# Two score masks written as bytes on GpSimd, score copies moved up, and the 64th score picked for two tiles at a time

## The diff under test

- The excess over the pivot leaves ACT. POOL writes it in its stead as one byte for each score, into the upper byte of a bf16 number whose lower byte stays zero: (score - pivot) times 2^100, which as a byte is 0 or 255. The mask of scores under the 64th is written the same way. The matrix that PE multiplies both masks with is half the identity.
- PE computes the score tiles of the next head inside the loop over `b_below` and `b_turn`, and ACT copies them there. The attend products follow in one run behind them.
- `b_least` is split: `b_next8` takes the 8 largest of one tile, and `b_least` picks the 64th score for two tiles at once. PE goes on with the next tile once `b_next8` is done.
- The copy of the head's values (`b_vh`) and of the log row move from DVE to POOL.
- DVE no longer waits for all four picks to be stored and logged before the next pivots.
- The final test for rows that need the slow path looks at two more columns.

Semaphores that were only renamed, in two other stages, are left out of the diff below.

```diff
--- before.py
+++ after.py
...
 MARK = -3.0e38
 MASKED = -1.0e30
-HUGE = 2.0 ** 126
+STEEP = 2.0 ** 100
+FLAT = 2.0 ** -60
...
         ones = sb("ones", [P, P])
         ones_bf = sb("ones_bf", [P, P], BF16)
-        raised = sb("raised", [P, P], BF16)
-        lowered = sb("lowered", [P, P], BF16)
+        halved = sb("halved", [P, P], BF16)
         blockmask = sb("blockmask", [P, P])
         headmask = sb("headmask", [P, HC])
...
         b_above = (w["qkvT"][:].rearrange("p a d -> p (a d)")[:, 0:SC].bitcast(BF16)
                    .rearrange("p (a n) -> p a n", a=2))
+        above_top = b_above.bitcast(U8).rearrange("p a (n c) -> p a n c", c=2)[:, :, :, 1]
+        unsel_top = b_unsel.bitcast(U8).rearrange("p a (n c) -> p a n c", c=2)[:, :, :, 1]
         b_dead = (sq[:, 0, :].bitcast(BF16),
                   w["qkvT"][:].rearrange("p a d -> p (a d)")[:, SC:SC + SC // 2].bitcast(BF16))
...
         b_vh = b.take(2, CTB * V1)
         b_oT = w["projT"][:].rearrange("p a d -> p (a d)")
-        b_skip = b.take(2, 9)
-        b_pick = b.take(2, 9)
+        b_skip = b.take(2, 2, 9)
+        b_pick = b.take(2, 2, 9)
         b_all = b.take(4, TB)
         b_den = b.take(TB)
...
             def b_below(i, j, k):
-                wait(pe, "b_least", i * 16 + (4 * j + k))
+                wait(pe, "b_next8", i * 16 + (4 * j + k))
                 for hh in range(2):
                     b_products(wide[1], j, k, hh, more=True)
                 pe.wait_ge(sem("b_above"), i * 16 + (4 * j + k + 1))
                 for hh in range(2):
-                    last = nc.tensor.matmul(wide[1][:, 512 * hh:512 * hh + 512], lowered[:],
+                    last = nc.tensor.matmul(wide[1][:, 512 * hh:512 * hh + 512], halved[:],
                                             b_above[:, k % 2, 512 * hh:512 * hh + 512], start=False, stop=True)
                 last.then_inc(sem("b_below"), 1)
...
                 n = 8 * j + kt
                 if kt == 0:
-                    pe.wait_ge(sem("b_unsel"), i * 16 + (4 * j + 4))
+                    pe.wait_ge(sem("b_unsel"), i * 20 + (5 * j + 4))
                     pe.wait_ge(sem("b_shiftT"), i * 4 + (j + 1))
                 wait(pe, "b_probs", i * 32 + (n - 1))
...
                 for k in range(TB):
                     last = nc.tensor.matmul(ps[:, k * P:(k + 1) * P], b_unsel[:, j % 2 * 4 + k, kt * P:(kt + 1) * P],
-                                            raised[:], start=False, stop=(k == TB - 1))
+                                            halved[:], start=False, stop=(k == TB - 1))
                 last.then_inc(sem("b_turned"), 1)
...
                         for kt in (2 * k, 2 * k + 1):
                             b_turn(*two, kt)
+                    if more and k >= 1:
+                        b_scores(*nxt, k - 1)
                 if one:
                     b_shifts(*one)
-                for k in range(TB):
-                    if more:
-                        b_scores(*nxt, k)
-                    if two:
-                        for kt in (2 * k, 2 * k + 1):
-                            b_attend(*two, kt)
+                if more:
+                    b_scores(*nxt, 3)
+                if two:
+                    for kt in range(CTB):
+                        b_attend(*two, kt)
             for k in range(TB):
...
                 act.wait_ge(sem("b_scores"), i * 16 + (4 * j + k + 1))
-                wait(act, "b_unsel", i * 16 + (4 * (j - 2) + k + 1))
+                wait(act, "b_unsel", i * 20 + (5 * (j - 2) + k + 1))
+                wait(act, "b_total", i * 16 + (4 * (j - 2) + k + 1))
                 nc.scalar.activation(b_x[:, j % 2 * 4 + k, :], wide[0][:], ACT.Copy).then_inc(sem("b_s_copied"), 1)
-            def b_excess(i, j, k):
+            def b_sign(i, j, k):
                 if k == 0:
                     act.wait_ge(sem("b_pivot"), i * 4 + (j + 1))
-                wait(act, "b_below", i * 16 + (4 * j + k - 1))
-                nc.scalar.activation(b_above[:, k % 2, :], b_x[:, j % 2 * 4 + k, :], ACT.Relu,
-                                     bias=b_npiv[:, j % 2, k:k + 1]).then_inc(sem("b_above"), 1)
-            def b_sign(i, j, k):
                 wait(act, "b_signs", i * 16 + (4 * j + k))
                 nc.scalar.activation(b_dead[0], b_x[:, j % 2 * 4 + k, :], ACT.Sign, bias=b_npiv[:, j % 2, k:k + 1],
...
                 for k in range(TB):
                     if one:
-                        if k == 0:
-                            b_excess(*one, 0)
-                        if k < 3:
-                            b_excess(*one, k + 1)
                         b_sign(*one, k)
-                        if k >= 1:
-                            b_total(*one, k - 1)
+                    if two:
+                        b_weights(*two, 2 * k)
+                    if one and k >= 1:
+                        b_total(*one, k - 1)
+                    if two:
+                        b_weights(*two, 2 * k + 1)
+                    if more and k >= 1:
+                        b_copy(*nxt, k - 1)
                     if three and k == 1:
                         b_out_row(*three)
-                    if two:
-                        for kt in (2 * k, 2 * k + 1):
-                            b_weights(*two, kt)
                 if one:
+                    b_total(*one, 3)
                     b_shift_row(*one)
-                    b_total(*one, 3)
                 if more:
-                    for k in range(TB):
-                        b_copy(*nxt, k)
+                    b_copy(*nxt, 3)
             for k in range(TB):
...
                 nc.gpsimd.tensor_scalar(w_raw[n], w_raw[n], -ROUND, 1.0, ALU.add, ALU.mult).then_inc(sem("w_whole"), 1)
-            def b_unsel_of(i, j, k):
+            def b_above_of(head, k):
+                j = head % 4
                 if k == 0:
-                    wait(pool, "b_turned", i * 32 + 8 * (j - 1))
-                pool.wait_ge(sem("b_least"), i * 16 + (4 * j + k + 1))
-                nc.gpsimd.tensor_scalar(b_unsel[:, j % 2 * 4 + k, :], b_x[:, j % 2 * 4 + k, :], b_ext[:, j % 2, k, 10:11],
-                                        0.0, ALU.subtract, ALU.min).then_inc(sem("b_unsel"), 1)
-            def b_slot(i, j):
-                for k in range(TB):
-                    b_unsel_of(i, j, k)
+                    pool.wait_ge(sem("b_pivot"), head + 1)
+                wait(pool, "b_below", 4 * head + k - 1)
+                nc.gpsimd.tensor_scalar(above_top[:, k % 2, :], b_x[:, j % 2 * 4 + k, :], b_npiv[:, j % 2, k:k + 1],
+                                        STEEP, ALU.add, ALU.mult).then_inc(sem("b_above"), 1)
+            def b_unsel_of(head, k):
+                j = head % 4
+                if k == 0:
+                    wait(pool, "b_turned", 8 * (head - 1))
+                pool.wait_ge(sem("b_least"), 4 * head + k + 1)
+                nc.gpsimd.tensor_scalar(unsel_top[:, j % 2 * 4 + k, :], b_x[:, j % 2 * 4 + k, :], b_ext[:, j % 2, k, 10:11],
+                                        -STEEP, ALU.subtract, ALU.mult).then_inc(sem("b_unsel"), 1)
+            def b_values(head):
+                wait(pool, "b_oT_ps", head - 1)
+                nc.gpsimd.tensor_copy(b_vh[:, head % 2, :], vB[:, head * (CTB * V1):(head + 1) * (CTB * V1)]
+                                      ).then_inc(sem("b_vh"), 1)
+            def b_logged(head):
+                pool.wait_ge(sem("b_least"), 4 * head + 4)
+                nc.gpsimd.tensor_copy(b_log[:, head * LOG:(head + 1) * LOG],
+                                      b_ext[:, head % 2].rearrange("p k n -> p (k n)")).then_inc(sem("b_unsel"), 1)
             for n in range(4):
                 pool.wait_ge(sem(f"stored{n}"), 16 * len(B_UNITS) // 4)
+            nc.gpsimd.memset(b_above, 0.0).then_inc(sem("pool_step"), 1)
+            nc.gpsimd.memset(b_unsel, 0.0).then_inc(sem("pool_step"), 1)
+            pool.wait_ge(sem("pool_step"), 8)
             for head in range(HEADS):
-                b_slot(head // 4, head % 4)
+                b_values(head)
+                b_above_of(head, 0)
+                b_above_of(head, 1)
+                for k in range(TB):
+                    b_unsel_of(head, k)
+                    if k < 2:
+                        b_above_of(head, k + 2)
+                b_logged(head)
             for tt in range(T):
...
             nc.vector.tensor_scalar(negident[:], ident[:], -1.0, None, ALU.mult)
             nc.vector.tensor_copy(ident_bf[:], ident[:])
-            nc.vector.tensor_scalar(raised[:], ident[:], HUGE, None, ALU.mult)
-            nc.vector.tensor_scalar(lowered[:], ident[:], -HUGE, None, ALU.mult)
+            nc.vector.tensor_scalar(halved[:], ident[:], 0.5, None, ALU.mult)
             nc.vector.tensor_copy(ones_bf[:], ones[:])
...
                 return stepped(ins)
-            def b_least(i, j, k):
-                h, n = j % 2, 4 * j + k
-                dve.wait_ge(sem("b_below"), i * 16 + (n + 1))
```

(87 more changed lines are left out.)

## The program it belongs to

```python
def _L0_xattn_ref(query, key, value, Wq, Wk):
    B, S, D, H, K_TOP = (2, 512, 256, 16, 64)
    ...
    def _straight_through_topk_fwd_math(scores):
        soft = jax.nn.softmax(scores, axis=-1)
        vals, idx = jax.lax.top_k(soft, K_TOP)
        ...
        hard = jnp.zeros_like(soft).at[b_i, h_i, q_i, idx].set(vals)
        return hard / (hard.sum(axis=-1, keepdims=True) + 1e-09)
    q = _split_heads(jnp.einsum('bsd,ed->bse', query, Wq))
    k = _split_heads(jnp.einsum('bsd,ed->bse', key, Wk))
    v = _split_heads(value)
    scores = jnp.einsum('bhqa,bhka->bhqk', q, k) * SCALE
    w = _straight_through_topk_fwd_math(scores)
    e = jnp.einsum('bhqv,bhva->bhqa', w, v)
```

## Where the time went without the edit

| what | value |
|---|---|
| median of 3 runs | 1732.31 us (1723.84 to 1733.89) |
| the profiled execution's own time, its span | 1730.13 us, 1727.9 us |
| granted TensorE clock, mean | 0.821 |
| busy share of PE, DVE, ACT, POOL | 77%, 65%, 57%, 29% |

### Profiler output for the unedited kernel

One profiled execution on the slowest core, in us unless ns is written; L12 is line 12 of the kernel. 1 busy time (PEld: TensorE's weight loads), 2 busy tenths in 40 slices (PEclk: granted clock), 3 DMA queues, 4 the chain that ended last, 5 costly groups with the idle time before them and its releaser, 6 DMA issues.

```text
span 1727.9 us, 22107 instructions
## 1 busy us (share of the span) xinstructions
PE 1329.4 (77%) x5229; PEld 549.9 (32%) x5296; DVE 1118.8 (65%) x5400; ACT 984.9 (57%) x1668; POOL 499.2 (29%) x149
## 2 busy tenths in 40 slices
PE   6695388788877787787788778878855679999987
PEld 2451122222222222222222222222212345555664
DVE  5636877776686776767676777677538745554635
ACT  5324576566666766676577567757611247775331
POOL 0400354344434543453345335434500000000000
PEclk9896588876797888878778878887777889999968
DMA  7014000000000000000000000000010021110001
GB/s 280 0 52 144 3 10 18 11 10 10 13 16 10 9 18 10 10 10 18 10 9 12 16 9 9 17 12 1 1 20 1 11 94 44 43 44 15 1 0 50
DMA packets 34511, 46.25 MB, mean 27 GB/s; under 512 B 5186, under 2 KB 27252, under 8 KB 33652
## 3 DMA queue, kind: packets, MB, share of 16 engines
q1 hardware_dynamic: 34420, 45.32, 7.9%
HBM read 36.39 MB, written 8.91 MB: 26 GB/s over the span
## 4 chain that ended last, share of the span: by engine, by line
PE 40%; DVE 30%; ACT 17%; issue 9%; DMA 1%; SPq 1%; POOL 0%; DVEq 0%; ACTq 0%; POOLq 0%; another core or an unknown queue 0%
DVE work L1432 5%; DVE work L1490 5%; PE wide L492 4%; DVE work L1489 4%; PE bank L797 4%; ACT w_qkvT L1030 4%; PE wide L611 4%; PE wide L609 4%; ACT sq L1036 4%; PE wide L587 3%; PE wide L485 3%; PE wide L608 3%; ACT w_qkvT L1045 3%; PE wide L568 3%; PE wide L787 2%
## 5 line engine op out<-in xcount | busy, mean ns | idle before, releaser
L1260 POOL TENSOR_SCALAR work<-work 128x1024 bf16<-128x1024 f32 x128 | 473.3, 3702 | 710.5 <-DVE work L1450 417.5
L1432 DVE MAX8 work<-work 128x8 f32<-128x64 f32 x2048 | 320.8, 220 | 8.6 <-ACT work L1023 8.6
L587 PE MATMUL wide<-w_qkvT,lowered 128*128 128x512 bf16 x256 | 117.2, 555 | 170.2 <-ACT w_qkvT L1030 170.2
L1030 ACT ACTIVATE w_qkvT<-work 128x1024 bf16<-128x1024 f32 x128 | 142.8, 1139 | 173.5 <-DVE work L1505 173.5
L568 PE MATMUL wide<-work,w_conv2T 128*128 128x512 bf16 x481 | 183.0, 465 | 74.6 <-DVE work L1450 37.7
L1023 ACT ACTIVATE work<-wide 128x1024 f32<-128x1024 f32 x128 | 130.3, 1018 | 124.1 <-PE wide L568 121.7
L1447 DVE MAX8 work<-wide 128x8 f32<-128x1024 f32 x128 | 156.8, 1225 | 0.4
L1445 DVE TENSOR_SCALAR work<-below,work 128x9 f32<-128x9 f32 x128 | 58.4, 456 | 147.0 <-ACT sq L1036 123.1
L1036 ACT ACTIVATE sq<-work 128x1024 bf16<-128x1024 f32 x128 | 145.4, 1136 | 0.0
L1045 ACT ACTIVATE w_qkvT<-work 128x1024 bf16<-128x1024 f32 x128 | 145.2, 1135 | 0.0
L609 PE MATMUL wide<-sq,ones_bf 3*128 3x512 bf16 x256 | 128.0, 500 | 7.3 <-issue 4.9
(11 more groups left out here) (290 smaller groups left out, 1997.5 us busy)
## 6 DMA issues: line engine op xcount, KB each, us to landing
work<-bk_dram SPq DMA_DIRECT2D x64, 96.0 KB
bk_dram<-work SPq DMA_DIRECT2D x8, 384.0 KB, 5.7
w_conv2T<-bq_dram SPq DMA_DIRECT2D x64, 48.0 KB
work<-dq_dram SPq DMA_DIRECT2D x64, 48.0 KB
work<-dk_dram SPq DMA_DIRECT2D x64, 48.0 KB
vB<-in_ctxV SPq DMA_DIRECT2D x1, 2176.0 KB, 8.5
ctxT<-in_ctxT SPq DMA_DIRECT2D x1, 2048.0 KB, 17.6
work<-bk_dram SPq DMA_DIRECT2D x32, 64.0 KB
```

Of the source, the lines that this page charges most:

```text
L587: last = nc.tensor.matmul(wide[1][:, 512 * hh:512 * hh + 512], lowered[:], b_above[:, k % 2, 512 * hh:512 * hh + 512], start=False, stop=True)
L1030: nc.scalar.activation(b_above[:, k % 2, :], b_x[:, j % 2 * 4 + k, :], ACT.Relu, bias=b_npiv[:, j % 2, k:k + 1]).then_inc(sem("b_above"), 1)
L1260: nc.gpsimd.tensor_scalar(b_unsel[:, j % 2 * 4 + k, :], b_x[:, j % 2 * 4 + k, :], b_ext[:, j % 2, k, 10:11], 0.0, ALU.subtract, ALU.min).t ...
L1432: return nc.vector.max(b_cand[:, j % 2, :, blk * TB + k], runs[:, :, blk, :])
```

## A guess before measuring

The top-64 stage was bound by a chain round DVE, ACT and PE, 33.8 us a head. Gains of 3.6 + 0.9 less 1.0 make 3.5 us x 32 heads = 112 us; 1732 - 112 = 1620 us, range 1550 to 1700.

## Measured

Change in run time: +8.5%.

| | median us | runs | span of the profiled execution | granted clock |
|---|---|---|---|---|
| before | 1730.17 | 1723.84 to 1733.89 | 1727.9 | 0.821 |
| changed | 1876.64 | 1874.79 to 1878.87 | 1875.2 | 0.801 |

The ratio is 1.0852, 95% interval 1.0824 to 1.0881: the change makes the kernel 146 us slower. The forecast was 1620 us.

A forecast was written before the change was run, and what follows sets the result against it.

The forecast's parts named there:

- the price of POOL's masks: Top-64 stage, POOL: eight masks at 1046 ns each, some 9 us a head, which POOL has free.
- the second form: POOL's masks: the form that adds and multiplies, 1046 ns, against 3702 ns for subtracting and taking a minimum.
- the early copies: Top-64 stage, ACT: four score copies of 1.02 us replace the excess, 4 x 1.14 us a head, inside the loop.
- The wait of DVE for the first score copy: Top-64 stage, before the next pivots: DVE waits 3.6 us a head, which the early copies take off the chain.
- ACT's first count: Top-64 stage, after the pivots: with the excess gone from ACT, it starts about 2 us sooner.
- The rival: Top-64 stage, POOL: byte output or subtraction keeps masks at 3.7 us; head 41 us, about 1960 us; chance of slower 0.15.
- The score products in PE's loop: Top-64 stage, PE: a cost of 0.4 to 0.9 us in each of three turns, set against the gains.
- the pick for two tiles at once: Top-64 stage: delays the third mask by a pair of picks, about 1 us in some heads; 1.0 us subtracted.

## Review

### Why the prediction was wrong

**What made the kernel slower.** The change made the kernel 146 us slower, and two things in it do this, each shown by a run. The mask of scores under the 64th is written on POOL by a subtraction and a multiplication, which takes 3.75 us a tile; with an addition of the negated score in its place the operation took 1.12 us and the kernel 1785.3 instead of 1876.6 us. And ACT's copy of an older head's attend result was moved behind the first early score copy, with PE waiting for it in the middle of its loop; with that one line moved back ahead, the kernel took 1811.7 us. With both it took 1711.6 us, 1.3% below the kernel before. What was lost, 146 us, is less than the 165 us that these two give back together, so what is left of the change, with the two extra negations a head, is worth some 19 us here.

**The step that failed: the price of POOL's masks.** The prediction priced eight masks a head at 1046 ns each, some 9 us that POOL has free, since "the bytes are written by the second form", add and multiply. Four of them are; the other four subtract, as the diff shows, and those four took 3751 ns. There were two rows to price them by, and these differed in both operations. The runs show that one operation of the pair is enough. With a byte output, subtract and multiply takes 3751 ns and add and multiply 1120 ns; with a bf16 output, subtract and minimum takes 3702 ns, add and minimum 3702 ns and add and multiply 1046 ns, all at 128 x 1024. The Trainium skill's page "GPSIMD Engine Reference", section 4.1 Engine selection, says of GpSimd that elementwise work with one input is roughly line-rate. The add-and-multiply rows bear that out: they are close to what the other engines' passes over one 128 x 1024 input take here, 1.02 us for ACT's score copy and 1.22 us for DVE's 8 largest. The three other pairs take over three times as long, so here the measurements decide.

**A slow operation that had been free.** In the kernel before this mask took 3.70 us too, and who waited for it waited 2.3 us in the whole run. The change gave it new followers: ACT's early copies, which overwrite the scores that it reads, and POOL's own third and fourth excess masks. ACT waited 231.6 us for it. The prediction counted the early copies only as work that takes the excess's place on ACT; it did not ask when the buffer that they write would be free. The queue on POOL is not what costs: when POOL wrote all four excess masks ahead of the slow ones, the kernel took 1862.4 us, 14 us less and no more. That the copies cost is read from the waits, and simply undoing them gave nothing: with the slow mask kept, and the score products and copies put back at the end of the slot, the kernel took 1872.5 us, since the third tile ended 3.2 us sooner and the old wait ahead of the pivots came back with 3.4 us. A third follower is indirect and was not tried by itself: the value copy, which the change put on POOL ahead of the first excess mask, waits for attend products that PE now reaches late, and the first excess mask began 2.2 us after the pivots, against 0.1 us with the adding form.

**The order on ACT.** The prediction did not mention the result copy. PE hardly waited for it in the kernel before, 13.1 us in all, and 170.1 us in the changed one. That is 4.9 us a head more, most of the 5.85 us that are lost between the second and the third tile. Moving it back gave 65 us with the slow mask and 74 us with the fast one.

**What held.** The wait of DVE for the first score copy went away, as the prediction had said: from the fourth tile to the next pivots 3.87 us became 1.40, a gain of 2.5 us against 3.6 predicted, since the last pick and the head's output, which stood before and beside that wait, remain. ACT's first count starts 2.1 us sooner (0.05 us after the pivots instead of 2.14), as the prediction had it, and with the fast mask the second tile is done at 7.77 instead of 9.58 us.

**The rival.** The other side was named, with POOL at 3.7 us a mask and a head of 41 us, 1960 us in all. Its price came true for half of the masks, those with the very subtraction that the slow row had, so its chance of 0.15 was too low. Its path did not: it had the masks themselves in a row ahead of the next pivots, but these began 1.4 us after the fourth tile, and the time went where PE waits behind ACT. That a head took 38.35 us is near its 41 by luck.

**The size that would have been missed anyway.** Even with both causes out of the way the kernel took 1711.6 us, not 1620, and above the 1700 us that ended the range. The pivots took 12.8 us where they had taken 11.6, and the loop from tile 2 to tile 4 11.6 us where it had been 9.0, at a granted clock of 0.79 in the middle of the stage (0.81 before). The score products in PE's loop were priced at 0.4 to 0.9 us each; the waits for the copies between them, 75.9 us in all before PE's score products, were not priced at all. Two negations a head are in that number, too, and so is the pick for two tiles at once, which the prediction put at 1.0 us a head and no run took out. Which of these weighs most wasn't separated.

### What to carry to other kernels

Before a slow operation on an idle engine is left alone, list who reads what it writes and who overwrites what it reads after the change: work moved earlier meets the old readers of its buffer. Where an engine works through its program in order, a copy that may wait must not stand ahead of a small one that another engine needs in the middle of its loop. And price an operation by a row with exactly its pair of operations; one that differs in either is no price.

### What the runs showed of the hardware that I had not expected

- GpSimd's tensor_scalar on 128 x 1024 f32 took 1.12 us as add and multiply with a byte output two apart, 1.05 us to bf16, and 3.70 to 3.75 us in all three pairs with a subtraction or a minimum: subtract and multiply, add and minimum, subtract and minimum.
- 128 extra DVE operations on 4-byte columns, each waited for, made the kernel before 49 us longer, 0.38 us each, though one takes only 0.15 us itself; this went with a granted clock of 0.74 instead of 0.81 from 500 to 900 us.
- The pivots, untouched by the change, took 1.03 us a head longer, and two of their lines carry it: one has a mean of 502 ns, three a head (273 before), the other 653 ns (332 before). With the adding form and the result copy first, 502 is back at 272 ns, and a third line takes 1004 ns instead of 163. Here are the lines, of the changed kernel and of that experiment:

```profile
L1506 DVE TENSOR_TENSOR work<-work 128x256 f16<-128x256 f16 x96 | 48.2, 502 | 0.1
...
L1493 DVE TENSOR_SCALAR work<-work 128x4 f32<-128x4 f32 x32 | 20.9, 653 | 0.0
```

```profile
L1499 DVE TENSOR_SCALAR work<-work 128x4 f32<-128x4 f32 x32 | 32.1, 1004 | 0.0
...
L1509 DVE TENSOR_TENSOR work<-work 128x256 f16<-128x256 f16 x96 | 26.1, 272 | 0.1
...
L1496 DVE TENSOR_SCALAR work<-work 128x4 f32<-128x4 f32 x32 | 21.1, 660 | 0.0
```

POOL's masks run beside the pivots, but that alone doesn't explain it. Of the three instructions of L1506 in a head only the second is long. The first runs beside a mask too and has its old length, as here in the changed kernel (start, length):

```profile
704.90 7.68 POOL L1267 TENSOR_SCALAR work<-work 128x1024 uint8<-128x1024 f32 x2 [7.25 <-DVE work L1478]
...
707.02 0.28 DVE L1506 TENSOR_TENSOR work<-work 128x256 f16<-128x256 f16 x1
...
709.14 0.99 DVE L1506 TENSOR_TENSOR work<-work 128x256 f16<-128x256 f16 x1
...
712.51 0.27 DVE L1506 TENSOR_TENSOR work<-work 128x256 f16<-128x256 f16 x1
```

With the score products and copies put back at the end of the slot this line had a mean of 280 ns again, under masks of 3.71 us. The reason stays open.
